# Expert units ordered by token pair, with operands and accumulators resident and split weights streamed

### What is the reference?

```python
g = jnp.einsum('bsd,edf->ebsf', h, Wg)
u = jnp.einsum('bsd,edf->ebsf', h, Wu)
expert_outs = jnp.einsum('ebsf,efd->ebsd', jax.nn.silu(g) * u, Wd)
expert_output = jnp.einsum('be,ebsd->bsd', gating_probs, expert_outs)
shared = jnp.einsum('bsf,fd->bsd', jax.nn.silu(h @ Sg) * (h @ Su), Sd)
sg = shared_gate_prob[:, :, None]
return (1.0 - sg) * expert_output + sg * shared      # x is added to it by the caller
```

### Which lines change?

The outer order becomes pair, then expert, then slice: 72 units in a row work on one pair. Token operands and the pair's accumulator stay on the chip for all of them, and the DRAM scratch for both is gone. Weights are now split for each of the 72 units of the first pair as they come up, a unit ahead: gate and up weights into four slots (`gu_w`), down weights, two slices at a time, into two slots (`dn_w`). The split parts are stored in DRAM, and the other three pairs load them from there, every slice once a pair. The down weights get an array and a staging buffer of their own, and four sums of blocks are made and split of them too; with the bounds in the diff (`FIRST, END = NU, NU`) nothing reads these sums, and the code guarded by `seven(n)` and `closing(n, ...)` never runs. It is left out below. In the first pair GpSimd, which had no elementwise work before, subtracts to form the low parts of the weights (from the third slice on, and of all down weights). The staging buffers lie inside `acc`.

```diff
-    NG = NE * NP
-    NU = NG * NF
+    NS = NE * NF
+    NH = NS // 2
+    NU = NP * NS
     LAG = 2
+    FIRST, END = NU, NU
+    NJ = (END - FIRST) // 2
+    PAIRS = NF // 2
+    def seven(n):
+        return FIRST <= n < END
+    def plain(m):
+        return m if m < FIRST else m - (END - FIRST)
...
-        w_hi = sb("w_hi", [P, NF, NOPER * P], F32R)
-        w_lo = sb("w_lo", [P, NF, NOPER * P], F32R)
+        gu_w = sb("gu_w", [P, 4, 2, NOPER * P], F32R)
+        dn_w = sb("dn_w", [P, 2, 2, 8 * P], F32R)
         xop = sb("xop", [P, 2, NX, 2, TB], F32R)
+        hop = sb("hop", [P, 7, 2, TB], F32R)
+        hsum = sb("hsum", [P, 4, TB])
         out_acc = sb("out_acc", [P, 2, 2, K, TB])
-        stage = sb("stage", [P, 2, 10 * P])
-        split = sb("split", [P, 2, NOPER * P], F32R)
-        work = sb("work", [P, 4, TB])
+        acc = sb("acc", [P, 2, 2, K, TB])
+        stage = acc[:, 0].rearrange("p a b n -> p (a b n)").rearrange("p (i n) -> p i n", i=2)
+        dstage = acc[:, 1].rearrange("p a b n -> p (a b n)").rearrange("p (i n) -> p i n", i=2)
+        work = sb("work", [P, 2, TB])
+        xsum = sb("xsum", [P, 2, TB])
...
+        gu_scratch = nc.dram_tensor("gu_scratch", [NS, P, 2 * NOPER * P], F32, kind="Internal").ap()
+        dn_scratch = nc.dram_tensor("dn_scratch", [NH, P, 2 * 8 * P], F32, kind="Internal").ap()
...
+        def split_down(n):
+            if n >= NS:
+                return None
+            f = n % NF
+            if n == 1 or f >= 3 and f % 2 == 1 or f == 0 and n > 0:
+                return n // 2
+            return None
...
             def load_raw(k):
-                if k >= 2:
-                    sp.wait_ge(wlo_dve, lo_dve(k - 2))
-                    if k - 2 < NF:
-                        sp.wait_ge(wlo_raws, k - 1)
+                if k >= 4:
+                    sp.wait_ge(wlo_pool, 2 * (k - 3))
+                elif k >= 2:
+                    sp.wait_ge(wlo_dve, 2 * (k - 1))
                 e, s = divmod(k, NF)
                 sp.dma_start(stage[:, k % 2, 4 * P:], w_dram[e, s]).then_inc(raw_landed[k % 2], 16)
...
+            def load_draw(q):
+                if q >= 2:
+                    sp.wait_ge(dlo_done, 2 * (q - 1))
+                e, s = divmod(q, PAIRS)
+                sp.dma_start(dstage[:, q % 2, 4 * P:], d_dram[e, s]).then_inc(draw_landed[q % 2], 16)
+            def store_gu(k):
+                if k >= 2:
+                    sp.wait_ge(wlo_pool, 2 * (k - 1))
+                else:
+                    sp.wait_ge(wlo_dve, 2 * (k + 1))
+                sp.dma_start(gu_scratch[k], gu_w[:, k % 4].rearrange("p h n -> p (h n)").bitcast(F32)).then_inc(gu_stored[k % 4], 16)
+            def store_dn(q):
+                sp.wait_ge(dlo_done, 2 * (q + 1))
+                sp.dma_start(dn_scratch[q], dn_w[:, q % 2].rearrange("p h n -> p (h n)").bitcast(F32)).then_inc(dn_stored[q % 2], 16)
+            def load_gu(n):
+                sp.wait_ge(p_done[3], n - 3)
+                sp.wait_ge(gu_stored[n % 4], 16 * (NS // 4))
+                sp.dma_start(gu_w[:, n % 4].rearrange("p h n -> p (h n)").bitcast(F32), gu_scratch[n % NS]).then_inc(gu_landed[n % 4], 16)
+            def load_dn(q):
+                last = 2 * (q - 2) + 1
+                if seven(last):
+                    sp.wait_ge(q_done[4], (last - FIRST) // 2 + 1)
+                else:
+                    sp.wait_ge(d_done[1], plain(last) + 1)
+                sp.wait_ge(dn_stored[q % 2], 16 * (NH // 2))
+                sp.dma_start(dn_w[:, q % 2].rearrange("p h n -> p (h n)").bitcast(F32), dn_scratch[q % NH]).then_inc(dn_landed[q % 2], 16)
+            def load_tokens(p, t):
+                sp.dma_start(out_acc[:, p % 2, t], x_dram[2 * p + t]).then_inc(acc_landed[p % 2], 16)
...
+            for n in range(NU):
+                p, r = divmod(n, NS)
+                if n + 2 < NS:
+                    load_raw(n + 2)
+                if n % 2 == 0 and n // 2 + 1 < NH:
+                    load_draw(n // 2 + 1)
                 if n == 2:
+                    load_tokens(1, 0)
+                    load_tokens(1, 1)
+                if n < NS:
+                    store_gu(n)
+                if n % 2 == 0 and 2 <= n <= NS:
+                    store_dn(n // 2 - 1)
+                if NS <= n + 3 < NU:
+                    load_gu(n + 3)
+                if n % 2 == 0 and NS <= n < NU:
+                    load_dn(n // 2)
+                if p >= 1 and r == NF:
                     for t in range(2):
+                        sp.wait_ge(acc_done[t], NE * p)
+                        sp.dma_start(out_dram[2 * (p - 1) + t], out_acc[:, (p - 1) % 2, t]).then_inc(stored, 16)
+                    if p + 1 < NP:
+                        sp.wait_ge(stored, 32 * p)
+                        load_tokens(p + 1, 0)
+                        load_tokens(p + 1, 1)
...
             def product(bank, a, b, n, first):
-                s, x = n % NF, n // NF % 2
+                s, x = n % 4, n // NS % 2
                 out = gu_ps[:, bank, :]
                 c = slice(a * P, (a + 1) * P)
-                nc.tensor.matmul(out, w_hi[:, s, c], xop[:, x, b, 0], start=first, stop=False, skip_group_check=True)
-                nc.tensor.matmul(out, w_lo[:, s, c], xop[:, x, b, 0], start=False, stop=False, skip_group_check=True)
-                return nc.tensor.matmul(out, w_hi[:, s, c], xop[:, x, b, 1], start=False, stop=True,
+                nc.tensor.matmul(out, gu_w[:, s, 0, c], xop[:, x, b, 0], start=first, stop=False, skip_group_check=True)
...
             def down(t, d, m):
-                s = m % NF
+                s = m // 2 % 2
                 out = down_ps[:, t, d, :]
-                c = slice((D1 + d) * P, (D1 + d + 1) * P)
-                nc.tensor.matmul(out, w_hi[:, s, c], h_hi[:, m % 2, t], start=(s == 0), stop=False)
-                nc.tensor.matmul(out, w_lo[:, s, c], h_hi[:, m % 2, t], start=False, stop=False)
-                return nc.tensor.matmul(out, w_hi[:, s, c], h_lo[:, m % 2, t], start=False, stop=(s == NF - 1))
-            def down_wait(t, m):
-                pe.wait_ge(hlo_done[t], m + 1)
+                first, last = m % NF == 0, m % NF == NF - 1
+                blk = ((E11, E21), (E12, E22))[m % 2][d]
+                c = slice(blk * P, (blk + 1) * P)
+                h = hop[:, 2 * (m % 2) + t]
+                nc.tensor.matmul(out, dn_w[:, s, 0, c], h[:, 0], start=first, stop=False, skip_group_check=True)
+                nc.tensor.matmul(out, dn_w[:, s, 1, c], h[:, 0], start=False, stop=False, skip_group_check=True)
+                return nc.tensor.matmul(out, dn_w[:, s, 0, c], h[:, 1], start=False, stop=last, skip_group_check=True)
+            def down_wait(t, d, m):
+                if d == 0:
+                    pe.wait_ge(hlo_done[t], plain(m) + 1)
+                    if t == 0:
+                        dn_wait(m // 2)
                 if m % NF == 0 and m > 0:
-                    pe.wait_ge(scaled_done[t], m // NF)
+                    if not seven(m - 1):
+                        pe.wait_ge(scaled_done[t], m // NF)
+                    elif (t, d) == CH:
+                        pe.wait_ge(read_done[3], NJ)
+                    else:
+                        pe.wait_ge({QB2: p2_added, QB7: p7_added, QB4: p4_added}[t, d], NJ // PAIRS)
+            def dn_wait(q):
+                if q < NH:
+                    pe.wait_ge(dlo_done, 2 * q + 1)
+                else:
+                    pe.wait_ge(dn_landed[q % 2], 16 * ((q - NH) // 2 + 1))
...
+            def weight_wait(n, part):
+                if n < 2:
+                    pe.wait_ge(wlo_dve, 2 * n + part)
+                elif n < NS:
+                    pe.wait_ge(wlo_pool, 2 * (n - 2) + part)
+                elif part == 1:
+                    pe.wait_ge(gu_landed[n % 4], 16 * ((n - NS) // 4 + 1))
...
+                weight_wait(n, 1)
+                token_wait(n, B11)
+                if n > 0:
+                    pe.wait_ge(s1_done, n)
+                product(BX, A11, B11, n, True).then_inc(p_done[1], 1)
+                down_first(n)
+                weight_wait(n, 2)
+                token_wait(n, T3)
...
             def hi_raws(k):
                 act.wait_ge(raw_landed[k % 2], 16 * (k // 2 + 1))
-                if k < NF:
-                    nc.scalar.copy(w_hi[:, k, RAWS], stage[:, k % 2, RAWS]).then_inc(whi_done, 1)
-                else:
-                    if k > NF:
-                        act.wait_ge(split_hi_stored, 16 * (k - NF))
-                        act.wait_ge(wlo_dve, lo_dve(k - 1))
-                    nc.scalar.copy(split[:, 0, RAWS], stage[:, k % 2, RAWS]).then_inc(whi_done, 1)
+                if k >= 4:
+                    act.wait_ge(p_done[3], k - 3)
+                    act.wait_ge(gu_stored[k % 4], 16 * (k // 4))
+                nc.scalar.copy(gu_w[:, k % 4, 0, RAWS], stage[:, k % 2, RAWS]).then_inc(whi_done, 1)
             def hi_sums(k):
```

(250 more changed lines are left out.)

487 lines of the change are left out of this document (239 added, 248 removed).

### What did one profiled run look like?

One profiled execution on the slowest core, in us unless ns is written; L12 is line 12 of the kernel. 1 busy time (PEld: TensorE's weight loads), 2 busy tenths in 40 slices (PEclk: granted clock), 3 DMA queues, 4 the chain that ended last, 5 costly groups with the idle time before them and its releaser, 6 DMA issues.

```text
span 2178.1 us, 27766 instructions
## 1 busy us (share of the span) xinstructions
PE 2167.4 (100%) x9528; PEld 1790.1 (82%) x9528; DVE 1450.9 (67%) x2373; ACT 1185.4 (54%) x2190; POOL 0.2 (0%) x4
## 2 busy tenths in 40 slices
PE   9999999999999999999999999999999999999999
PEld 7888888888888888888888888888888888888887
DVE  8887657666667666665676567665666566765557
ACT  6656555554555555555555555555555555545454
POOL 0000000000000000000000000000000000000000
PEclk9999999999999999999999999999999999999999
DMA  5444932574355724484356634483257435572200
GB/s 215 170 185 159 372 127 108 193 291 172 147 193 185 295 91 166 151 297 164 139 193 235 239 132 173 160 316 127 100 193 291 172 147 192 194 281 89 97 30 39
DMA packets 65789, 393.21 MB, mean 181 GB/s; under 512 B 7472, under 2 KB 7472, under 8 KB 52784
## 3 DMA queue, kind: packets, MB, share of 16 engines
q1 hardware_dynamic: 65504, 390.92, 48.0%
q10 hardware_dynamic: 144, 0.52, 0.1%
HBM read 263.49 MB, written 130.02 MB: 181 GB/s over the span
## 4 chain that ended last, share of the span: by engine, by line
PE 96%; DMA 1%; DVE 1%; ACT 1%; issue 0%; DVEq 0%; ACTq 0%
PE gu_ps L328 20%; PE gu_ps L330 20%; PE gu_ps L329 20%; PE down_ps L337 12%; PE down_ps L339 12%; PE down_ps L338 12%; DMA w_scratch<-split 1%; ACT xop L437 0%; DMA stage<-w 0%; DVE w_lo L508 0%; ACT gu_ps L467 0%; ACT h L501 0%; DVE h_lo L508 0%; DVE u L584 0%; DVE h L626 0%
## 5 line engine op out<-in xcount | busy, mean ns | idle before, releaser
L328 PE MATMUL gu_ps<-xop,w_hi 128*128 128x512 f32 x2016 | 786.9, 390 | 4.2 <-ACT gu_ps L467 1.6
L329 PE MATMUL gu_ps<-xop,w_lo 128*128 128x512 f32 x2016 | 785.4, 390 | 0.0
L330 PE MATMUL gu_ps<-xop,w_hi 128*128 128x512 f32 x2016 | 785.4, 390 | 0.0
L612 DVE TENSOR_TENSOR u<-p_sb,gu_ps 128x512 f32<-128x512 f32 x288 | 198.1, 688 | 646.2 <-PE gu_ps L330 645.5
L501 ACT ACTIVATE h<-gu_ps 128x512 f32<-128x512 f32 x288 | 172.3, 598 | 539.9 <-PE gu_ps L330 539.9
L328 PEld LDWEIGHTS gu_ps<-xop,w_hi 128*128 128x128 f32 x2016 | 378.6, 188 | 88.3 <-ACT gu_ps L467 4.5
L337 PE MATMUL down_ps<-h_hi,w_hi 128*128 128x512 f32 x1152 | 449.0, 390 | 1.4 <-DVE work L595 0.7
L339 PE MATMUL down_ps<-h_lo,w_hi 128*128 128x512 f32 x1152 | 448.8, 390 | 0.0
L338 PE MATMUL down_ps<-h_hi,w_lo 128*128 128x512 f32 x1152 | 448.8, 390 | 0.0
L330 PEld LDWEIGHTS gu_ps<-xop,w_hi 128*128 128x128 f32 x2016 | 378.6, 188 | 78.4
L329 PEld LDWEIGHTS gu_ps<-xop,w_lo 128*128 128x128 f32 x2016 | 378.7, 188 | 77.5
(11 more groups left out here) (34 smaller groups left out, 528.5 us busy)
## 6 DMA issues: line engine op xcount, KB each, us to landing
xop<-x_scratch SPq DMA_DIRECT2D x32, 3584.0 KB, 14.0
w_scratch<-split SPq DMA_DIRECT2D x128, 576.0 KB, 4.6
w_hi<-w_scratch SPq DMA_DIRECT2D x64, 576.0 KB, 6.9
w_lo<-w_scratch SPq DMA_DIRECT2D x64, 576.0 KB, 8.6
acc_scratch<-out_acc SPq DMA_DIRECT2D x32, 1024.0 KB, 6.6
out_acc<-acc_scratch SPq DMA_DIRECT2D x32, 1024.0 KB
stage<-w SPq DMA_DIRECT2D x72, 384.0 KB, 3.6
x_scratch<-xop SPq DMA_DIRECT2D x4, 3584.0 KB, 13.6
```

The source lines that it names most:

```text
L328: nc.tensor.matmul(out, w_hi[:, s, c], xop[:, x, b, 0], start=first, stop=False, skip_group_check=True)
L329: nc.tensor.matmul(out, w_lo[:, s, c], xop[:, x, b, 0], start=False, stop=False, skip_group_check=True)
L330: return nc.tensor.matmul(out, w_hi[:, s, c], xop[:, x, b, 1], start=False, stop=True, skip_group_check=True)
L612: nc.vector.tensor_tensor(u2[:, n % 2], p7_sb[:], gu_ps[:, BY, :], ALU.add).then_inc(u2_done, 1)
```

### How fast was the old version?

| | |
|---|---|
| time, median of 3 runs | 2179.35 us (2179.22 to 2179.48) |
| time of the profiled execution | 2179.86 us |
| its span in the trace | 2178.1 us |
| TensorE matmuls busy (9528) | 2167.4 us |
| VectorE busy (2373 instructions) | 1450.9 us |
| ScalarE busy (2190 instructions) | 1185.4 us |
| GpSimd busy (4 instructions) | 0.2 us |
| DMA | 393.21 MB, mean 181 GB/s |
| granted TensorE clock | 1.0 of full speed |

### What did the forecast say?

TensorE was taken to set the time, with the added splitting fitting into other engines' idle time. 2179.35 us, minus 1 for start-up, plus 2 for some late down weights, gave about 2180.4 us; range 2177 to 2197.

### What happened to the run time?

New time over old: 1.0329, so slower.

The kernel takes 2251.05 us after the change (median of 4, 2249.87 to 2252.29) against 2179.41 us before (median of 4): a ratio of 1.0329, interval 1.0311 to 1.0347, so 71.6 us slower. The profiled execution took 2252.29 us.

What follows compares the result with a forecast made beforehand.

Steps and rivals of the forecast that it cites:

- TensorE's work stays, and the streaming of weights in the later pairs costs nothing: All 33 matmuls of a unit and 24 warm-up ones stay; weight traffic replaces scratch traffic behind loads two or three units ahead.
- Start-up gives back 1 us: At the kernel's start, smaller casts and subtractions were to take 1 us off the time.
- VectorE's added 2.2 us fit into the 3.44 us that it idles ahead of the u addition: First-pair units: four small sums, four more every second unit, about 2.2 us, fit VectorE's 3.44 us idle.
- ScalarE has room for the two down casts: Two down casts of 0.62 us were to fit ScalarE's 1.63 us idle before the last silu.
- GpSimd has 1.5 us for the low down weights and may miss that in 27 units, 0.6 us each, 16 us in all: Low down weights: 1.38 us passes; at 2.1 us, or waiting out a 0.69 us VectorE operation, 27 stalls give 2196 us.
- This way to slower: GpSimd late with low down weights, by its own slowness or one VectorE operation: 16 us, 2196 us; chance 0.35.

### Why was the prediction wrong?

The main cause: GpSimd, which now makes the low parts of the weights, and VectorE take turns when both read from SBUF. With GpSimd's subtractions replaced by fills that read nothing and last at least as long (the first pair's low weight parts are then zeros), the loss fell from 71.6 to 18.9 us and VectorE's multiply from 1273 to 688 ns. With subtractions that nothing waits for added to the kernel before, in a quarter of its units, the time rose by 16.5 us and the multiply to 1019 ns. The Trainium skill, SBUF — State Buffer, "Who interferes with whom", says that a VectorE instruction with two SBUF inputs contends with a GpSimd instruction that reads SBUF and not with one that only writes it, and that the ports they share are locked for a whole instruction, so that the one issued second blocks; the traces agree, with 1273 ns beside subtractions, 688 ns beside fills, and 675 ns for an addition with a PSUM operand beside subtractions. Two multiplies and two subtractions that met filled 4.0 us, the sum of their own lengths (1.3 and about 2.6 us).

- TensorE's work stays, and the streaming of weights in the later pairs costs nothing: right. TensorE was busy for 470.00 of 470.00 us and 530.00 of 530.00 us there.
- Start-up gives back 1 us: wrong. The first 15 us gained 0.5 us of busy time, but the third unit lost 4.1 us between matmul starts where it had lost 0.1 us, about 3 us of it because TensorE ran at half clock there.
- VectorE's added 2.2 us fit into the 3.44 us that it idles ahead of the u addition: this is the step that failed. The idle time was read from an ordinary unit and as if VectorE worked alone; what GpSimd's subtractions do to VectorE was put at nothing. With the fills, TensorE's waits for u were left in an expert's third unit alone, start-up apart, so in the other units the added sums by themselves do fit. GpSimd has up to four subtractions in a unit, of 1.0 to 1.4 us each when not held up, and while one runs VectorE's multiplies, small sums and low parts of h stand still. At an expert's end 2 x 1.22 us of scaling and accumulation come in as well. The third unit of an expert alone lost 25.9 us over eight experts.
- ScalarE has room for the two down casts: right on its busy time (1212.0 us in all), wrong on its order. Its cast of the gate/up sums waits for VectorE and stood ahead of the copy that both u additions need. With the copy put first the waits for u went from 23.1 to 5.3 us, new waits of 13.1 us for the first silu came in their place, and the kernel took 2229.5 us; with the fills as well, 2189.8 us.
- GpSimd has 1.5 us for the low down weights and may miss that in 27 units, 0.6 us each, 16 us in all: the mechanism was right and its size too small. TensorE waited for them 25 times, 19.9 us by the waits and 24.2 us between matmul starts. This way to slower was given 0.35, with one VectorE operation waited out; that VectorE in its turn is held up by GpSimd's operations, and brings u and an expert's scaled sums late, was not in the sum. Those waits were 26.2 us (19 times) and 7.1 us (8 times) between matmul starts, more than the 24.2 us for the down weights, which VectorE had delayed as well: 3.4 us for two subtractions of about 2.6 us.

The unread down sums carry a part of that load: without them the kernel took 2220.7 us. And VectorE is no place for the low parts either, in the place tried: with GpSimd idle and without the sums it took 2214.0 us, with 17.9 us of waits for the low down weights.

What stays open: how the last 10.3 us (fills, copy first) divide. The trace names 5.0 us of waits for the silu, 1.0 us for a low down weight and the start-up; no run takes them away. Moving the down split a unit earlier was not tried.

### What carries over to other kernels?

Work moved to an idle GpSimd is not free for VectorE: where both read SBUF, add GpSimd's time to VectorE's queue for every operation with two SBUF inputs, and compare the sum with VectorE's idle time in the busiest unit, not in an ordinary one. Then follow each engine's order: an instruction that waits for the late engine holds up everything behind it, so what TensorE needs soonest goes ahead of it. Before work is moved to another engine, ask in which unit its result is first read; 0.68 us after the unit's start is a deadline.

### What did the runs show of the hardware?

- When not held up, a GpSimd subtraction of 512 float32 columns took 1.27 to 1.36 us against VectorE's 0.69 us (1.04 us where both operands and the result were one tile); beside VectorE's multiplies it took 1721 ns on average. A GpSimd fill of 512 columns took 528 ns, of 1024 columns 959 ns, and slowed no VectorE operation.
- TensorE fell to half clock twice in the kernel after, in the start-up and at 516 us (stretches as in the first table):

```profile
11.00:17.00 6.00, 4.83 (x18) 2.70 (x18) 5.45 (x12) 4.88 (x11) 0.00 (x0) 1.00 0.51 195
17.00:24.40 7.40, 5.71 (x22) 3.57 (x23) 6.88 (x15) 4.96 (x11) 2.38 (x2) 1.00 0.41 159
24.40:31.20 6.80, 5.79 (x15) 4.09 (x15) 5.96 (x8) 2.69 (x6) 4.78 (x3) 0.52 0.32 107
...
441.00:447.00 6.00, 3.53 (x14) 2.13 (x14) 4.71 (x10) 2.89 (x6) 1.26 (x1) 1.00 0.30 109
...
510.00:516.00 6.00, 3.52 (x14) 2.12 (x14) 4.72 (x10) 2.88 (x6) 1.27 (x1) 1.00 0.28 112
516.20:519.60 3.40, 3.40 (x10) 2.62 (x9) 3.40 (x5) 1.16 (x3) 1.82 (x1) 0.50 0.80 315
```

The granted clock was 0.52 over the 6.8 us from 24.40 us, nearly all of them at the level of 1.2 GHz, behind 13.4 us in which TensorE had been idle for 2.9 us. Most of its 15 matmuls there started 0.43 us apart in place of 0.2267 us, about 3 us in all. The run with fills held 1.00 in the same stretch, with 26 matmuls. The second fall lasted 3.4 us and cost 1.4 us; TensorE had been idle for 2.5 of the 6 us before it. It had been idle just as long from 441 to 447 us, at the same place of the expert before, and the clock stayed at 1.00 there. What decided between the two is not shown.
